# The layer norm's root moved behind the products, products split by operand halves, and filler matmuls between the first real ones

## The chip, the cores and the metric

One Trainium2 chip, eight cores, one program on all of them. Two cores share a sequence of 1024 rows: each computes 512 output rows (4 tiles of 128), and first, for the running sums of the attention, the 512 rows ahead of them (4 prefix tiles, zeros for the first half of a sequence). The cores exchange nothing. The metric is the device time of the slowest core in microseconds, the median of several runs.

## The reference, cut to what matters

```
x = x + 0.5 * ffn(layernorm(x))
x = x + attn(layernorm(x))
x = x + 0.5 * ffn(layernorm(x))

layernorm(x) = (x - mean) / sqrt(var + 1e-5)
ffn(x):  base = x @ W.T + b;  logits = x @ gate_w.T + gate_b
         g = softmax(top2(logits)); delta = the two experts' (x @ A.T) @ B.T, weighted by g
         out = base + delta
attn(x): q, k, v = split(rms(x) @ w_qkv.T); q = rms(q); k = rms(k); w = exp(k)
         y = sigmoid(q) * (cumsum(w * v) / (cumsum(w) + 1e-6))
         u, g = split(y @ w_swiglu.T); out = x + (u * silu(g)) @ w_out.T
rms(x) = x * rsqrt(mean(x * x) + 1.19e-7)
```

All in 32-bit floats, model width 512, hidden width 2048, 8 experts of rank 16.

## The kernel before, in words

Every product is made of three matmuls in the type fp32r: an operand is split into a high half (a copy to fp32r, by ScalarE, `act_hi` L610) and a low half (what is left, by VectorE, `dve_low` L746, or for some weights by GpSimd, L1069), and high x high, high x low and low x high are summed in PSUM (`mm3`, L404).

Stage 1 goes over eight tiles of 128 rows. For each tile n, in the names that the orders use: `st1` takes mean and variance (VectorE, L759), `rstd1` the root and the shift -mean times root (GpSimd, `pool_rstd_shift` L983), `norm1` scales the rows (ScalarE, `act_norm` L641), `T1` transposes them (TensorE), `T1hi` and `T1lo` split them (ScalarE, VectorE). `AG` multiplies with the logits' and the experts' first weights (`pe_lora_a` L430: eight matmuls, four of 272 and four of 136 columns), `WAa` and `WAb` with the two halves of W (six matmuls of 512 columns each), `choice`, `ex` and `gating` choose and weigh the experts, `TG`, `TGhi`, `TGlo` transpose and split the result, `WB` adds the experts' second product (three matmuls). `resid1` adds half of the bias to the rows (GpSimd), `x1` the residual (VectorE). Then `st2`, `rstd2`, `norm2`, `T2`, `T2hi`, `T2lo` do the second layer norm, with the attention's rms folded into the same root, and `K` and `V`, for the last four tiles `Q`, are twelve matmuls each. `ksq`, `kscale`, `kexp` (ScalarE, GpSimd, ScalarE) make exp(rms(k)) and `wv` w times v (VectorE). Prefix tiles are only summed (`accw`, `accv`, GpSimd). `TPW`, `TPV` transpose these sums, `carry` reduces them, and for each of the last four tiles `TW`, `TWV`, `TE` transpose w, wv and exp(-q), `scanw`, `scanv` run the cumulative sums, `den`, `recip`, `ymul`, `yhi`, `ylo` make y.

Stage 2 streams the 16 blocks of the hidden weights (`rec`, a part each for gate, up and down) and runs gate, up and down products on all four tiles. Stage 3, the tail, is the second feed-forward for the four output tiles; its first parts run under the last passes of stage 2.

Weights of stage 1 (`piece` 0 to 9: the logits' and experts' weights, two halves of W, the experts' second weights, and two halves each of K, V, Q) come by DMA into four staging buffers. `hi:n` and `lo:n` split piece n. SyncE issues all transfers, in the order of `SP_STAGE1`; a piece waits for its buffer, x:4 and later for `x1` four tiles back.

The order of the work on every engine is written out by hand in strings (L73 to L108 and L122 to L143): an engine takes its words from left to right, and each word waits on semaphores for what it needs. So a word that waits holds up all behind it on its engine. On TensorE ten matmuls on a zeroed tile stand ahead of the first word (`WARM_UP`, L1128). On ScalarE the start reads `norm1:0 hi:0 norm1:1 T1hi:0 T1hi:1 hi:1`, before and after alike.

Of the kernel before, what the change touches and what calls it, by code (L numbers as in the profile page):

```python
# [1183 lines left out]
```

## Time and profile before

| | us |
|---|---|
| median of three runs (282.88 to 283.22) | 283.08 |
| the profiled execution | 282.75 |
| its span, slowest core (core 5) | 280.9 |
| its spans, all cores | 278.9 to 280.9 |
| TensorE busy | 270.9 |
| VectorE busy | 179.9 |
| ScalarE busy | 107.4 |
| GpSimd busy | 80.4 |

The span runs from the first to the last instruction of a core; the execution's own time is 1.85 us above it. Busy times are those of core 5. A matmul's duration in the trace is longer than its distance to the next one, since they are pipelined: for rates, starts are to be compared. The zeroed matmuls and the transposes are 32-bit and appear as two records for one matmul, or one for one transpose.

### The profile page before, as it was taken

Reading aid. Unit: us, or ns where it says so; the run is one execution under the profiler, and the core shown is the slowest. Engines: PE = TensorE matmul, PEld = TensorE weight load, DVE = VectorE, ACT = ScalarE, POOL = GpSimd, SP = SyncE. Lnnn points to the kernel's source line nnn. Section 1 sums busy time; section 2 is a strip of 40 time slices with the busy share of each in tenths; the row PEclk is TensorE's granted clock in tenths of the full one; section 3 lists DMA queues with packets and bytes.
Section 4 is the critical chain, followed back from the end, with each engine's and each line's share of the span. In section 5 each row is a group of like instructions: output and inputs, shape, how many; then the busy total and the mean of one; then the engine's idle time right before and its main releaser. Section 6 shows DMA issues by size and latency. Waiting matters only on the chain.

```text
span 280.9 us, 4195 instructions; the slowest of 8 cores (278.9 to 280.9 us)
## 1 busy us (share of the span) xinstructions
PE 270.9 (96%) x1452; PEld 231.8 (83%) x1452; DVE 179.9 (64%) x436; ACT 107.4 (38%) x208; POOL 80.4 (29%) x138
## 2 busy tenths in 40 slices
PE   5798999989999999999999999999999999999995
PEld 5676888778888887899888888888899999999883
DVE  2558875555599999997755344455456635775583
...
GB/s 166 284 202 121 187 39 3 53 208 0 3 0 128 96 2 0 0 5 38 145 156 63 53 111 112 112 112 95 46 122 186 2 0 3 0 2 0 0 77 75
DMA packets 5924, 21.13 MB, mean 75 GB/s; under 512 B 784, under 2 KB 912, under 8 KB 5904
## 3 DMA queue, kind: packets, MB, share of 16 engines
...
q14 instruction: 8, 0.07, 0.1%
...
## 4 chain that ended last, share of the span: by engine, by line
PE 81%; DVE 6%; POOL 5%; issue 3%; DMA 2%; ACT 1%; SPq 0%; POOLq 0%; DVEq 0%; ACTq 0%
PE bank_o L405 9%; PE bank_o L407 9%; PE bank_o L406 9%; PE bank_u L405 5%; PE bank_u L407 5%; PE bank_u L406 5%; PE side_b L407 4%; PE side_b L405 4%; PE side_b L406 4%; PE bank_g L405 3%; PE bank_g L406 3%; PE bank_g L407 3%; PE side_a L405 3%; PE side_a L407 3%; PE side_a L406 3%
## 5 line engine op out<-in xcount | busy, mean ns | idle before, releaser
L980 POOL TENSOR_SCALAR ve<-mv 128x1 f32<-128x1 f32 x4 | 0.8, 190 | 138.4 <-DVE mv L766 138.3
L747 DVE TENSOR_TENSOR res<-raw,res 128x512 fp32r<-128x512 f32 (+2 forms) x34 | 24.3, 741 | 3.4 <-ACT res L611 2.8
L611 ACT ACTIVATE h_hi<-hid 128x256 fp32r<-128x256 f32 (+1 forms) x22 | 11.3, 515 | 38.0 <-DVE hid L939 38.0
L611 ACT ACTIVATE res<-raw 128x512 fp32r<-128x512 f32 (+2 forms) x36 | 23.3, 682 | 2.2 <-DMA raw<-resident 2.2
L747 DVE TENSOR_TENSOR h_lo<-hid,h_hi 128x256 fp32r<-128x256 f32 (+1 forms) x22 | 12.0, 546 | 12.8 <-ACT h_hi L611 12.8
L933 DVE SCALAR_TENSOR_TENSOR hid<-hid,bank_g 128x256 f32<-128x256 f32 (+1 forms) x14 | 7.2, 514 | 18.7 <-ACT hid L725 18.6
L646 ACT ACTIVATE norm<-x,shift,rs 128x512 f32<-128x512 f32 x16 | 13.0, 811 | 14.6 <-POOL shift L1000 14.6
L405 PE MATMUL bank_o<-res,xt_hi 128*128 128x512 f32 x40 | 16.9, 423 | 1.0 <-DVE xt_lo L747 1.0
L407 PE MATMUL bank_o<-res,xt_lo 128*128 128x512 f32 x40 | 16.2, 404 | 0.0
L406 PE MATMUL bank_o<-res,xt_hi 128*128 128x512 f32 x40 | 16.1, 402 | 0.0
L933 DVE SCALAR_TENSOR_TENSOR hid<-hid,side_a 128x512 f32<-128x512 f32 (+1 forms) x8 | 4.7, 587 | 17.8 <-ACT hid L725 17.6
L405 PE MATMUL bank_o<-res,h_hi 128*128 128x512 f32 x40 | 15.8, 394 | 0.0
L407 PE MATMUL bank_o<-res,h_lo 128*128 128x512 f32 x40 | 15.7, 392 | 0.0
L406 PE MATMUL bank_o<-res,h_hi 128*128 128x512 f32 x40 | 15.6, 390 | 0.0
L725 ACT ACTIVATE hid<-bank_g 128x256 f32<-128x256 f32 (+1 forms) x14 | 6.4, 460 | 23.4 <-PE bank_g L407 23.4
L764 DVE BATCH_NORM_STATS2 bn<-x 128x6 f32<-128x512 f32 x16 | 11.0, 690 | 4.0 <-DMA x<-x_rows 3.7
L405 PE MATMUL bank_u<-res,xt_hi 128*128 128x512 f32 x32 | 13.0, 406 | 0.1
L405 PE MATMUL side_b<-res,xt_hi 128*128 128x512 f32 x32 | 12.8, 400 | 0.0
L686 ACT ACTIVATE w_tok<-bank_u 128x512 f32<-128x512 f32 x8 | 4.8, 597 | 20.8 <-PE bank_u L407 17.5
L407 PE MATMUL bank_u<-res,xt_lo 128*128 128x512 f32 x32 | 12.5, 392 | 0.0
L407 PE MATMUL side_b<-res,xt_lo 128*128 128x512 f32 x32 | 12.5, 392 | 0.0
L406 PE MATMUL bank_u<-res,xt_hi 128*128 128x512 f32 x32 | 12.5, 389 | 0.0
...
## 6 DMA issues: line engine op xcount, KB each, us to landing
...
```

What stands on the lines that cost most here:

```text
L405: pe.matmul(acc, st_hi, mv_hi, start=start, stop=False)
L406: pe.matmul(acc, st_hi, mv_lo, start=False, stop=False)
L407: return pe.matmul(acc, st_lo, mv_hi, start=False, stop=stop)
L611: act.activation(dst, src, ACT.Copy).then_inc(S[ready], 1)
L646: act.activation(norm[k][:, :], rows, ACT.Identity, bias=shift_of[k][n % 2][:, :], scale=rs_of[k][n % 2][:, k - 1:k]).then_inc(S[f"norm{k} ...
L686: act.activation(w_tok[:, :], K_BANK[:, :], ACT.Square, accum_out=qk_sum["k"][:, :])\
L725: act.activation(hid[:, toks], hidden_banks(p)[0][:, toks], ACT.Tanh, scale=0.5)\
L747: dve.tensor_tensor(lo, src, f32(hi), ALU.subtract).then_inc(S[ready], 1)
L764: o(dve.bn_stats(bn6[:, :], rows))
L933: dve.scalar_tensor_tensor(out=hid[:, toks], in0=hid[:, toks], scalar=1.0, in1=gate[:, toks], op0=ALU.add, op1=ALU.mult).then_inc(S["gate_ ...
L980: o(pool.tensor_scalar(ve[:, 0:1], mv[:, 1:2], LN_EPS, 1.0, ALU.add, ALU.mult))
```

## The change

Three things at once, and new orders on all engines that go with them.

1. The rows are no longer scaled by the root before the transposes. `norm1`, `norm2` give mean - x (ScalarE, scale -1), in the tail x - mean (VectorE), and wait only for the statistics. The root is applied where a product is read: to the logits (`choice`), to the feed-forward's product (`x1`, `x3`), to v (`wv`). For k and q, whose rms cancels it, only the epsilon in `kscale`, `qscale` is scaled. GpSimd's small instructions change with it: the third one of `rstd1` makes root and half root with sign in place of the shift, `rstd2` has two more and one less, `kscale` gets a sign change, `qscale` loses one.
2. A product of three matmuls for each block of the contraction becomes words by halves: `Whh` (high x high, four matmuls), `Whl`, `Wlh`; for tile 0 (and Q of tile 4) further cut in `a` and `b`, the halves of the weights. Each waits only for the halves that it reads. `AG` becomes `AGh` and `AGl`, `WB` becomes `WBh` and `WBl`. The number of matmuls and their columns stay.
3. The ten matmuls on zeros become nine words `warm` of two matmuls, five ahead of `T1:0`, two ahead of `T1:1`, one each ahead of `AGh:0` and `AGh:1`.

The transfer of the constants is cut in two: the identity (64 KB) alone where both were, the rest later; pieces 1 and 2 go ahead of x:2 and of the bias.

```
-WARM_UP = 10
+LOW_WEIGHTS_LAST = {"W": (0, 1), "K": (0,), "V": (0,), "Q": (PRE,)}
 PE_STAGE1 = (
-    "T1:0 T1:1 AG:0 AG:1 T1:2 WAa:0 TG:0 WAa:1 WAb:0 WB:0 TG:1 WAb:1 WAa:2 WB:1 T2:0 AG:2 WAb:2 T1:3 K:0  "
...
+    "warm:0 warm:1 warm:2 warm:3 warm:4 T1:0 warm:5 warm:6 T1:1 warm:7 AGh:0 warm:8 AGh:1 AGl:0 AGl:1 Whha:0  "
+    "Whhb:0 Wlha:0 Wlhb:0 Whh:1 TG:0 Whla:0 Whlb:0 Wlh:1 WBh:0 T1:2 WBl:0 Whl:1 AGh:2 TG:1 Whh:2 WBh:1 WBl:1  "
+    "T2:0 AGl:2 Whl:2 Wlh:2 T1:3 Khha:0 Khhb:0 Klha:0 Klhb:0 AGh:3 Whh:3 TG:2 T2:1 AGl:3 Khla:0 Whl:3 WBh:2  "
+    "WBl:2 T1:4 Vhha:0 Vhhb:0 Vlha:0 Khlb:0 Wlh:3 TG:3 AGh:4 Vlhb:0 Whh:4 Vhla:0 T2:2 Vhlb:0 Khh:1 WBh:3  "
+    "Khl:1 WBl:3 Klh:1 AGl:4 Whl:4 Vhh:1 Vhl:1 T1:5 Wlh:4 TG:4 Khh:2 Khl:2 WBh:4 WBl:4 Vlh:1 Klh:2 AGh:5  "
...
 DVE_STAGE1 = (
...
+    "st1:0 st1:1 lo:0 T1lo:0 T1lo:1 lo:1 choice:0 gating:0 st1:2 choice:1 gating:1 TGlo:0 st1:3 x1:0 st2:0  "
...
 POOL_STAGE1 = (
...
+    "rstd1:0 rstd1:1 lo:2 lo:3 bias:0 resid1:0 resid1:1 rstd1:2 rstd1:3 resid1:2 lo:4 lo:6 resid1:3 resid1:4  "
+    "rstd2:0 kscale:0 rstd1:4 rstd1:5 accw:0 rstd2:1 rstd2:2 kscale:1 resid1:5 accv:0 lo:8 accw:1 rstd2:3  "
...
 SP_STAGE1 = (
-    "x:0 x:1 const:0 piece:0 bias:0 x:2 gbias:0 piece:1 piece:2 piece:3 piece:4 x:3 piece:5 piece:6 piece:7  "
-    "x:4 x:5 piece:8 piece:9 x:6 x:7 rec:0 rec:1")
+    "x:0 x:1 ident:0 piece:0 piece:1 piece:2 gbias:0 const:0 x:2 piece:3 bias:0 x:3 piece:4 piece:5 piece:6  "
+    "x:4 piece:7 x:5 piece:8 piece:9 x:6 x:7 rec:0 rec:1")
...
+        def pe_product(pe, k, n, acc, o, kind, kts=range(KT), stop=False):
+
+            tok, weight = KIND[kind]
+            part = xt(k, n)[tok]
             for kt in kts:
-                a, b = o + kt * D, o + (kt + 1) * D
-                cols = slice(kt * P, (kt + 1) * P)
-                last = mm3(pe, acc, hi[:, cols], lo[:, cols], res_hi[:, a:b], res_lo[:, a:b],
-                           kt == 0, stop and kt == KT - 1)
+                last = pe.matmul(acc, part[:, kt * P:(kt + 1) * P], res[:, weight, o + kt * D:o + (kt + 1) * D],
+                                 start=kind == "hh" and kt == 0, stop=stop and kt == KT - 1)
...
         def act_norm(act, k, n, rows):
 
-            act.wait_ge(S[f"rstd{k}"], n + 1)
+            act.wait_ge(S[f"stats{k}"], n + 1)
             if n:
                 act.wait_ge(S[f"t_done{k}"], n)
-            act.activation(norm[k][:, :], rows, ACT.Identity, bias=shift_of[k][n % 2][:, :],
-                           scale=rs_of[k][n % 2][:, k - 1:k]).then_inc(S[f"norm{k}"], 1)
+            act.activation(norm[k][:, :], rows, ACT.Identity, bias=mv_of[k][n % 2][:, 0:1],
+                           scale=-1.0).then_inc(S[f"norm{k}"], 1)
...
+            dve.wait_ge(S[f"rstd{SET[k]}"], n + 1)
+            scale = scale_of[k][n % 4][:, 0:1]
+            dve.scalar_tensor_tensor(out=lg[k][:, :], in0=b[:, ER:AG], scalar=scale, in1=gbias[:, :],
+                                     op0=ALU.mult, op1=ALU.add).then_inc(order, 1)
...
-                dve.scalar_tensor_tensor(out=x1[:, :], in0=w_bank(1, n)[:, :], scalar=0.5, in1=x0[n % len(x0)][:, :],
+                dve.scalar_tensor_tensor(out=x1[:, :], in0=w_bank(1, n)[:, :], scalar=scale_of[1][n % 4][:, 1:2],
...
-                dve.tensor_tensor(wv_tok[:, :], w_tok[:, :], V_BANK[:, :], ALU.mult).then_inc(S["wv_ready"], 1)
+                dve.wait_ge(S["rstd2"], n + 1)
+                dve.scalar_tensor_tensor(out=wv_tok[:, :], in0=V_BANK[:, :], scalar=scale_of[2][n % 4][:, 0:1],
+                                         in1=w_tok[:, :], op0=ALU.mult, op1=ALU.mult).then_inc(S["wv_ready"], 1)
...
-                o(pool.tensor_scalar(qk_ms[k][:, :], qk_sum[k][:, :], 1.0 / D, RMS_EPS, ALU.mult, ALU.add))
+                pool.wait_ge(S["rstd2"], n + 1)
...
+                o(pool.tensor_scalar(qk_ms[k][:, :], qk_sum[k][:, :], 1.0 / D, scale_of[2][n % 4][:, 1:2],
+                                     ALU.mult, ALU.add))
...
+                    pool.tensor_scalar(k_neg[:, :], qk_r[k][:, :], -1.0, 1.0, ALU.mult, ALU.mult)\
+                        .then_inc(S["k_scale"], 1)
```

## Rows read from the trace of the kernel before

**Rows 1.** The page's head and section 1: busy us (share), instructions.
```profile
span 280.9 us, 4195 instructions; the slowest of 8 cores (278.9 to 280.9 us)
...
PE 270.9 (96%) x1452; PEld 231.8 (83%) x1452; DVE 179.9 (64%) x436; ACT 107.4 (38%) x208; POOL 80.4 (29%) x138
```

**Rows 2.** In order of time, core 5: start, duration, engine, line, operation [idle before].
```profile
1.30 3.98 PE L1128 MATMUL bank_g<-w_acc 128*128 128x128 f32 x20 [1.30 <-POOL minus_half L1096]
...
4.51 0.18 DVE L766 BATCH_NORM_AGGREGATE mv<-bn 128x2 f32<-128x6 f32 x1
...
6.17 0.81 ACT L646 ACTIVATE norm<-x,shift,rs 128x512 f32<-128x512 f32 x1 [4.16 <-POOL shift L1000]
...
7.12 0.63 PE L411 MATMUL bank_o<-const,norm 128*128 128x128 f32 x4 [1.84 <-ACT norm L646]
...
7.66 0.66 ACT L611 ACTIVATE res<-raw 128x544 fp32r<-128x544 f32 x1 [0.68 <-DMA raw<-resident]
...
9.07 1.12 PE L411 MATMUL side_b<-const,norm 128*128 128x128 f32 x4 [1.32 <-ACT norm L646]
...
10.37 0.57 PE L438 MATMUL bank_o<-res,xt_hi 128*128 128x272 f32 x1 [0.18 <-DVE xt_lo L747]
...
12.27 0.43 PE L438 MATMUL bank_u<-res,xt_hi 128*128 128x272 f32 x1
...
12.32 1.06 ACT L611 ACTIVATE res<-raw 128x1024 fp32r<-128x1024 f32 x1 [1.50 <-DMA raw<-resident]
...
15.03 0.79 PE L405 MATMUL bank_o<-res,xt_hi 128*128 128x512 f32 x1
...
26.34 0.60 PE L411 MATMUL bank_g<-const,norm 128*128 128x128 f32 x4
```

**Rows 3.** In order of time, core 5, TensorE at 57 us.
```profile
57.24 0.66 PE L411 MATMUL bank_g<-const,norm 128*128 128x128 f32 x4 [1.17 <-ACT norm L646]
```

**Rows 4.** In order of time, core 5, TensorE, twelve matmuls apart.
```profile
34.80 0.39 PE L405 MATMUL side_b<-res,xt_hi 128*128 128x512 f32 x1
...
37.54 0.39 PE L405 MATMUL bank_u<-res,xt_hi 128*128 128x512 f32 x1
```

**Rows 5.** Stretches, core 5: us, PE, PEld, DVE, ACT, POOL busy, PEclk, DMA, GB/s.
```profile
10.00:15.00 5.00, 4.82 (x21) 4.30 (x20) 3.77 (x14) 3.18 (x5) 3.15 (x5) 0.50 0.91 285
...
15.00:20.00 5.00, 5.00 (x18) 3.95 (x17) 2.66 (x18) 2.07 (x5) 3.61 (x2) 0.69 0.60 156
```

**Rows 6.** The same view, core 5, 4.5 to 5 us.
```profile
4.50:5.00 0.50, 0.50 (x6) 0.50 (x6) 0.49 (x2) 0.00 (x0) 0.14 (x1) 1.00 0.32 22
```

**Rows 7.** Core 7: a stretch, then in order of time.
```profile
15.00:20.00 5.00, 4.88 (x21) 3.85 (x22) 3.33 (x21) 1.61 (x4) 4.50 (x3) 1.00 0.53 154
...
25.05 0.60 PE L411 MATMUL bank_g<-const,norm 128*128 128x128 f32 x4
```

**Rows 8.** Groups of VectorE: count | busy us, mean ns | idle before.
```profile
L813 DVE SCALAR_TENSOR_TENSOR bank_o<-const,bank_o 128x8 f32<-128x8 f32 x7 | 1.6, 235 | 0.0
...
L881 DVE TENSOR_TENSOR wv_tok<-w_tok,side_b 128x512 f32<-128x512 f32 x8 | 5.4, 681 | 1.1 <-PE side_b L407 1.1
```

**Rows 9.** Groups of ScalarE and GpSimd, core 5, same columns.
```profile
L686 ACT ACTIVATE w_tok<-bank_u 128x512 f32<-128x512 f32 x8 | 4.8, 597 | 20.8 <-PE bank_u L407 17.5 <-DVE wv_tok L881 3.3
...
L1037 POOL TENSOR_SCALAR k_ms<-k_sum 128x1 f32<-128x1 f32 x8 | 1.5, 191 | 9.9 <-ACT w_tok L686 9.9
...
L1038 POOL TENSOR_TENSOR k_r<-k_ms,minus_half 128x1 f32<-128x1 f32 x8 | 4.4, 549 | 0.7
...
L1069 POOL TENSOR_TENSOR res<-skip,res 128x1024 fp32r<-128x1024 f32 x2 | 4.8, 2380 | 1.7 <-ACT res L611 1.7
```

**Rows 10.** A stretch of core 5, columns as in rows 5.
```profile
80.00:100.00 20.00, 20.00 (x104) 16.67 (x104) 19.34 (x47) 8.36 (x18) 8.70 (x20) 1.00 0.23 79
```

**Rows 11.** In order of time, core 5, the end of stage 1.
```profile
127.83 0.42 DVE L747 TENSOR_TENSOR y_lo<-w_acc,y_hi 128x256 fp32r<-128x256 f32 x1
...
129.54 0.22 PE L405 MATMUL bank_g<-y_hi,rec_hi 128*128 128x128 f32 x1
```

More of the change, by code:

```diff
@@ L119 @@
 PE_UNDER = {17: "T:0",
-            18: "AG:0 T:1",
-            19: "AG:1",
+            18: "AGh:0 AGl:0 T:1",
+            19: "AGh:1 AGl:1",
             20: "TG:0",
-            21: "WAa:0 TG:1"}
-DVE_UNDER = {16: "x2:0 st:0 norm:0 x2:1",
-            17: "st:1 Tlo:0 norm:1",
+            21: "Whh:0 TG:1"}
+DVE_UNDER = {16: "x2:0 st:0 x2:1 norm:0",
+            17: "st:1 norm:1 Tlo:0",
             18: "Tlo:1 choice:0",
@@ L134 @@
 PE_TAIL = (
-    "WAa:1 WAb:0 WAb:1 T:2 WB:0 WB:1 T:3 AG:2 WAa:2 AG:3 WAa:3 TG:2 WAb:2 TG:3 WB:2 WAb:3 WB:3")
+    "Whl:0 Wlh:0 Whh:1 WBh:0 T:2 WBl:0 Whl:1 T:3 Wlh:1 AGh:2 AGl:2 AGh:3 Whh:2 AGl:3 WBh:1 Whl:2 TG:2 Wlh:2  "
+    "WBh:2 Whh:3 WBl:1 TG:3 WBl:2 Whl:3 Wlh:3 WBh:3 WBl:3")
 DVE_TAIL = (
-    "TGlo:1 x2:2 st:2 x2:3 norm:2 st:3 norm:3 Tlo:2 x3:0 x3:1 Tlo:3 choice:2 gating:2 choice:3 gating:3  "
-    "TGlo:2 x3:2 TGlo:3 x3:3")
+    "x2:2 x2:3 st:2 st:3 norm:2 norm:3 TGlo:1 x3:0 Tlo:2 Tlo:3 choice:2 gating:2 choice:3 TGlo:2 gating:3  "
+    "x3:1 x3:2 TGlo:3 x3:3")
 ACT_TAIL = (
@@ L208, in build_program @@
         ve_of = {k: [sb(f"ve{k}_{i}", [P, 2]) for i in range(2)] for k in (1, 2)}
-        rs_of = {k: [sb(f"rs{k}_{i}", [P, 2]) for i in range(2)] for k in (1, 2)}
-        shift_of = {k: [sb(f"shift{k}_{i}", [P, 1]) for i in range(2)] for k in (1, 2)}
+        rs_of = {1: [sb(f"rs1_{i}", [P, 2]) for i in range(2)]}
+        rs_of[2] = [sb(f"rs2_{i}", [P, 2]) for i in range(4)]
+        scale_of = {1: [sb(f"scale1_{i}", [P, 2]) for i in range(4)], 2: [sb(f"scale2_{i}", [P, 2]) for i in range(4)]}
         for k in TAIL:
@@ L501, in pe_stage1 @@
                     pe.wait_ge(S["carry_order"], 1)
-                pe_from_x(pe, 2, n, V_BANK[:, :], O_V).then_inc(S["v_done"], 1)
-            elif name == "Q":
-                if m == 0:
-                    res_wait(pe, RES)
+            elif matrix == "Q":
                 if m > 0:
                     pe.wait_ge(S["eq_ready"], m)
-                pe_from_x(pe, 2, n, Q_BANK[:, :], O_Q).then_inc(S["q_done"], 1)
+        def pe_stage1(pe, name, n):
+            m = n - PRE
+            if name == "warm":
+                if n == 0:
+                    pe.wait_ge(S["const_ready"], 1)
+                for _ in range(2):
+                    pe.matmul(T2_BANK[:, 0:P], w_acc[:, 0:P], w_acc[:, 0:P], start=True, stop=True)
+            elif name == "T1":
+                if n == 0:
+                    pe.wait_ge(S["ident_loaded"], 16)
+                pe_transpose_norm(pe, 1, n)
+            elif name == "AGh":
+                if n > 1:
+                    pe.wait_ge(S["gated1"], n if n > 2 else 1)
+                if m > 2:
+                    pe.wait_ge(S["cumwv_ready"], m - 2)
+                if n == 0:
+                    pe.wait_ge(S["res_hi_ready"], 1)
+                    piece_lo_wait(pe, 0)
+                pe_lora_a_hi(pe, 1, n)
+            elif name == "AGl":
+                pe_lora_a_lo(pe, 1, n)
+            elif name[0] in "WKVQ" and name[1:3] in KIND:
+                matrix, kind, half = name[0], name[1:3], name[3:]
+                kts = {"": range(KT), "a": range(KT // 2), "b": range(KT // 2, KT)}[half]
+                if kind == "hh" and half in ("", "a"):
+                    pe_bank_free(pe, matrix, n)
+                if n == 0 or n == PRE and matrix == "Q":
+                    piece = {"W": 1, "K": 4, "V": 6, "Q": 8}[matrix] + (half == "b")
+                    if kind == "hh":
+                        pe.wait_ge(S["res_hi_ready"], piece + 1)
+                    elif kind == "hl":
+                        piece_lo_wait(pe, piece)
+                k = 1 if matrix == "W" else 2
+                if kind == "hh":
+                    pe.wait_ge(S[f"xt_hi{k}"], n + 1)
+                elif kind == "lh":
+                    pe.wait_ge(S[f"xt_lo{k}"], n + 1)
+                o = {"W": O_W, "K": O_K, "V": O_V, "Q": O_Q}[matrix]
+                acc = {"W": w_bank(1, n), "K": K_BANK, "V": V_BANK, "Q": Q_BANK}[matrix]
+                final = kind == last_kind(matrix, n) and half in ("", "b") and matrix != "W"
+                last = pe_product(pe, k, n, acc[:, :], o, kind, kts, final)
+                if final:
+                    last.then_inc(S[{"K": "k_done", "V": "v_done", "Q": "q_done"}[matrix]], 1)
+            elif name == "TG":
+                if m > 1:
+                    pe.wait_ge(S["cumw_ready"], m - 1)
+                pe_lora_t(pe, 1, n)
+            elif name == "WBh":
+                if n == 0:
+                    pe.wait_ge(S["res_hi_ready"], 4)
+                    piece_lo_wait(pe, 3)
+                pe_lora_b(pe, 1, n, 0)
+            elif name == "WBl":
+                pe_lora_b(pe, 1, n, 1)
+            elif name == "T2":
+                pe_transpose_norm(pe, 2, n)
@@ L790, in dve_choice @@
             dve.wait_ge(order, base + 1)
-            dve.tensor_tensor(lg[k][:, :], lg[k][:, :], b[:, AG + ER:2 * AG], ALU.add).then_inc(order, 1)
+            dve.scalar_tensor_tensor(out=lg[k][:, :], in0=b[:, AG + ER:2 * AG], scalar=scale, in1=lg[k][:, :],
+                                     op0=ALU.mult, op1=ALU.add).then_inc(order, 1)
             dve.wait_ge(order, base + 3)
@@ L1124, in _ @@
         def _(pe):
-            pe.wait_ge(S["const_ready"], 1)
-            for _ in range(WARM_UP):
-                pe.matmul(T2_BANK[:, 0:P], w_acc[:, 0:P], w_acc[:, 0:P], start=True, stop=True)
-            pe.wait_ge(S["const_loaded"], 16)
             for name, n in fixed(PE_STAGE1):
```

201 lines of the change are left out of this document (98 added, 103 removed), and 47 rows, old and new, of tables (ACT_STAGE1, DVE_STAGE1, PE_STAGE1, POOL_STAGE1).

## The prediction

> **What bounds the kernel now.** I read the head and the first section of the profile's page, then the instructions in order of time, TensorE's above all, then stretches with the granted clock. TensorE is busy 270.9 of 280.9 us, and the eight cores end within 2 us of one another [rows 1]. In the order of time the gaps of TensorE sit almost all in the first 25 us: the ten matmuls on zeros end at 5.28 us, the transposes of tile 0 start at 7.12, those of tile 1 at 9.07, the first logits product at 10.37, the first product with W at 15.03. Tile 0 of the second layer norm is transposed at 26.34 [rows 2]. After that one wait stands out, 1.17 us at 57.24 [rows 3]. Otherwise product follows product: twelve matmuls of 512 columns take 37.54 - 34.80 = 2.74 us, 0.228 each [rows 4]. So a microsecond won before 26.34 reaches the end, unless another engine then fails to keep up; one won on VectorE, ScalarE or GpSimd alone is worth nothing.
>
> Inside the first 20 us the clock also costs. Core 5, the slowest, has a granted clock of 0.50 (1.2 GHz) from 10 to 15 us and 0.69 on the mean from 15 to 20, so 0.50 until about 18.1 [rows 5]; two idle pieces, ahead of 7.12 and of 9.07, went before. A logits product took 12.27 - 10.37 = 1.90 us there [rows 2]; half of that, 0.95, is what I use at 2.4 GHz.
>
> **The start, step by step.** The layer norm's root leaves the path of the transposes. Now: statistics end at 4.51 + 0.18 = 4.69, GpSimd makes root and shift, ScalarE subtracts from 6.17 for 0.81, TensorE starts at 7.12, 0.14 after it [rows 2]. After: ScalarE starts at about 4.8, ends at 5.6, T1:0 starts at 5.75, 1.4 earlier. It does not pass on. ScalarE still does hi:0 ahead of norm1:1, and hi:0 waits for the transfer of piece 0: 7.66 [rows 2]. That transfer now has 64 KB of constants ahead of it in place of 132, and the stretch from 4.5 to 5 us in which the queue moves only 22 GB/s [rows 6] may go with the long constant rows. Bounds: 0 and 1.0 us earlier; I take 0.4, so 7.25. Then hi:0 0.66, norm1:1 0.8, and T1:1 at 8.7 in place of 9.07.
>
> What gains is what follows. AGh:0 needs only the high half of the transposed tile, not the low half that VectorE makes; it can go at about 9.2. warm:7 (four records, 0.1 to 0.2 us each by the 20 in 3.98 us [rows 2]) stands in front: 9.7. Next, the W products: now piece 1 reaches ScalarE at 12.32 and TensorE waits for its low half until 15.03 [rows 2]. In SP's new order pieces 1 and 2 go ahead of bias and x:2, 512 KB earlier; at the 285 GB/s of that stretch [rows 5] that is 1.8 us, and the shorter constants come on top. And with products split by operand halves, Whha:0 needs hi:1 alone. hi:1 can then run from 9.4 to 10.5, before TensorE is through the logits products.
>
> Work of TensorE from 9.7 to T2:0: 34 matmuls of 512 columns (W of tiles 0 and 1, 24; B of both, 6; Whh:2, 4) at 0.228 is 7.8; 2.7 logits products at 0.95, 2.6; T1:2 0.44; two gate transposes and warm:8, 0.5. Sum 11.3, so 21.0 if nothing waits. Two things do. The gate chain on VectorE (lo:1, choice, gating, st1:2, choice:1, gating:1, TGlo:0) ends near 18, and WBl:0 stands behind it; following the queues by their rows I get T2:0 at 22.0. Second, the clock. Filler or not, TensorE stands idle from about 7.1 to 8.7, waiting for T1:1's operand; if the clock falls on the slowest core and comes back near 14.5 (my guess: earlier than the 18.1 of now, as TensorE has work without a break sooner), half of the 4.8 us from 9.7 is lost, 2.4, and T2:0 is at 24.4. On core 7, whose record shows 1.00 from 15 to 20, T2:0 came at 25.05 against 26.34 [rows 2, 7]: a price of 1.3 us for core 5's slow stretch in this order. I take 22.5. At T2:0 the new order has done four matmuls of W for tile 2 in place of six (-0.46), but AGh:2 too (+0.7): 0.25 us more of the rest is done. Gain at the start: 26.34 - 22.5 + 0.25 = 4.1, between 2.2 (24.4) and 5.5 (21.0).
>
> The Trainium skill, "TensorE: Matmul & The Clock Gate", on the HAM clock gate: the clock starts low, rises after sustained work and falls after idleness. By that rule filler between the first products keeps the clock up, and T2:0 would be at the early end, 22.0; the rows agree that idle pieces preceded the fall, and do not show whether gaps of 1.6 us with filler between them are short enough.
>
> The same skill, "DMA: Bandwidth & Descriptors", Bandwidth, gives 0.95 us for a transfer of 64 KB against 6.15 for 1 MB. By it const split in two small transfers would cost the queue about a microsecond more in all, which speaks against the split; the half that matters here is the first alone, and the second lies behind piece 2.
>
> **The wait at 57.24.** T2:3 waits for the ScalarE subtraction, this for GpSimd's root and shift, which stand behind three residual sums and a piece of weights in GpSimd's queue. The subtraction now waits for the statistics only: 1.17 us go [rows 3]. Nothing else is late there by more than that. Bounds 0 and 1.2; I take 1.2.
>
> **What is added.** VectorE: the two logit sums become scalar_tensor_tensor; such an instruction on 8 columns takes 235 ns [rows 8], so an addition of under 0.24 us for each of the two, more likely 0.08; 12 tiles. wv_tok changes form on 512 columns, 681 ns as tensor_tensor [rows 8]; I take the other form at the same, bounds 0 and 0.24 as above. x1, choice and wv now wait for the root as well. For x1 GpSimd's queue must have passed rstd1:n; it stands ahead of resid1:n, for which x1 waits anyway. GpSimd: kscale gets a third instruction, rstd2 two more, each 191 ns by the k_ms row [rows 9], and they wait about 0.2 us for one another: near 0.4 us per tile of K, 0.4 per tile of rstd2. This lies on a loop that the change tightens: Kn must be squared, scaled, exponentiated before K's bank is free for Kn+1. Square 0.60 [rows 9] and its accumulator, 0.2 more by estimate; GpSimd 0.19 + 0.55 [rows 9] and 0.4 + 0.2 for the new instruction and gaps; the exponential, of the square's size, 0.7: some 2.7 us together. In the new order of TensorE 4.5 to 5.6 us of other work (sums of 0.228 per matmul) lie between the end of one K and the next Khh, so 1.8 us are spare for GpSimd to be busy with something else; a piece of weights takes 2.38 there [rows 9]. I take 0.3 us of new stalls in total; bounds 0 and 2.5 (one such piece in the way once).
>
> VectorE's dense stretch: 19.34 of 20 us between 80 and 100 [rows 10], and it runs so until the last low half of y, begun 127.83, while TensorE reaches the first product that needs it at 129.54 [rows 11]: 127.83 + 0.42 leaves 1.3 us spare. The stretch begins when TensorE transposes the prefix sums; its work is the same set plus some 0.3 us, and TensorE's work behind that point grows by 0.7. So it moves forward with TensorE and does not take the gain back.
>
> Stage 2 and the tail keep their work. In the tail DVE's subtraction no longer waits for the root, where TensorE did not wait for it. Nothing there.
>
> **Sum**, against the profiled execution: 282.75 - 4.1 - 1.2 + 0.3 = 277.75. The median of the runs is 283.08, 0.33 higher, so **278.1 us**.
>
> **Rivals.**
> A fast start without any new stall: T2:0 at 21.0 to 22.0 and everything behind it dense: 283.08 - 5.5 - 1.2 = 276.4. For it: the densely packed TensorE behind 26 us. Against: idle from 7.1 to 8.7.
>
> The clock falls and filler delays real work: T2:0 at 24.4, gain 2.2 + 1.2 - 0.3: 280.0. For it: T1:1 still sits behind a transfer; the slowest of eight cores counts. Against: filler at 6 us and products from 9.7 on.
>
> The start does not do what it says: piece 1 and 2 arrive no sooner, AG and W as now, only the wait at 57.24 and about 1 us at the first logits product go: 280.9. Against it: the queue works its transfers off in order of issue, and 512 KB move.
>
> Slower than before: the K loop on GpSimd becomes the bound. If each of seven passes costs 1.2 us over its 4.5 to 5.6 us, 8.4 come on and 5.0 go: 286.5. It decides from 0.7 us per pass on. For it: GpSimd gets more instructions, 2.38 us pieces stand among them, and kscale waits for rstd2 too. Against: rstd2:n stands ahead of kscale:n anyway, and the transposes no longer wait for this queue at all.
>
> **Chances.** Forecast (277 to 279.3) 0.52, the fast start 0.15, clock lost 0.18, start unchanged 0.08, GpSimd bound 0.07; about 0.2% (0.6 us) is what a measurement of this kernel can tell from none. Faster than 282.5: all of the first three, most of the fourth: 0.91; within 0.2% 0.03; slower 0.06. The range runs from 275.9, the fast start with a little more, to 280.9: it leaves out the slower cases and the edges.
>
> **What would show it.** In the changed profile T1:0 near 5.8, T1:1 near 8.7, AGh:0 near 9.7, T2:0 near 22.5, no wait for an ACT norm after it, TensorE dense from there, its last matmul about 5 us earlier than now. Wrong if: the granted clock is 0.50 beyond 15 us on the slowest core (second rival), TensorE waits for w_tok of ScalarE ahead of Khh (the slower case), or waits for y_lo at the end of stage 1 (VectorE did not move forward).

## The result, and the profile after

The changed kernel takes 279.07 us (278.74 to 279.48, four runs) against 283.15 of the kernel before beside it (282.88 to 283.88): a ratio of 0.985, interval 0.983 to 0.988. Forecast were 278.1, in a range of 275.9 to 280.9. The profiled execution is the slowest of the four, 279.48; its slowest core is core 3. Three executions of the experiments below, at over 308 us with one die at a lower clock, are left out of their medians.

The page's head, section 1, and the granted clock of section 2 (40 equal slices), after:

```profile
span 277.6 us, 4277 instructions; the slowest of 8 cores (276.4 to 277.6 us)
...
PE 270.3 (97%) x1468; PEld 231.4 (83%) x1468; DVE 180.6 (65%) x436; ACT 106.9 (38%) x208; POOL 84.1 (30%) x158
...
PEclk9999999999999999999999999999999999999999
```

TensorE's busy time is that of before [rows 1], the span 3.3 us shorter: idle and slow time went, not work. The granted clock does not fall in the start on any core. In order of time, core 3 (start, duration, engine, line, operation, idle before and what ended it):

```profile
4.90 0.72 ACT L704 ACTIVATE norm<-x,mv 128x512 f32<-128x512 f32 x1 [2.90 <-DVE mv L825]
7.14 1.12 PE L424 MATMUL bank_o<-const,norm 128*128 128x128 f32 x4 [1.20 <-DMA const<-consts]
8.05 1.91 PE L508 MATMUL bank_g<-w_acc 128*128 128x128 f32 x8
8.23 0.66 ACT L669 ACTIVATE res<-raw 128x544 fp32r<-128x544 f32 x1 [2.61 <-DMA raw<-resident]
8.79 0.70 ACT L704 ACTIVATE norm<-x,mv 128x512 f32<-128x512 f32 x1
9.76 1.02 PE L424 MATMUL side_b<-const,norm 128*128 128x128 f32 x4
10.97 0.75 PE L457 MATMUL bank_o<-res,xt_hi 128*128 128x272 f32 x4
11.30 1.05 ACT L669 ACTIVATE res<-raw 128x1024 fp32r<-128x1024 f32 x1
13.37 1.15 PE L438 MATMUL bank_o<-res,xt_hi 128*128 128x512 f32 x4
23.07 0.60 PE L424 MATMUL bank_g<-const,norm 128*128 128x128 f32 x4
```

And T1:1 on core 7:

```profile
8.82 0.66 PE L424 MATMUL side_b<-const,norm 128*128 128x128 f32 x4 [0.86 <-ACT norm L704]
```

Core 3's rows are norm1:0, T1:0, warm:5 and 6, hi:0, norm1:1, T1:1, AGh:0, hi:1, Whha:0 and T2:0; against [rows 2] T2:0 moved from 26.34 to 23.07. Four things are to be seen. The subtraction is done at 5.62, but T1:0 now waits for the transfer of the identity. T1:1 starts later than before (9.76 against 9.07), since ScalarE stands before hi:0 until piece 0 has landed. And yet the first W product starts at 13.37 in place of 15.03, and behind it TensorE waits only once, 0.20 us for TGlo:0 at 19.41, and the clock is full, in the stretch that was at 0.50 and 0.69 [rows 5]:

```profile
10.00:15.00 5.00, 5.00 (x35) 4.73 (x34) 3.79 (x13) 3.11 (x5) 1.62 (x1) 1.00 0.99 300
15.00:20.00 5.00, 4.80 (x24) 3.69 (x23) 4.58 (x22) 1.27 (x4) 4.92 (x5) 1.00 0.84 206
```

The fourth: on core 3 TensorE was slow until about 10.5 us, although its record has 1.00 there. T1:0, warm:5 and 6, and T1:1 take 1.12, 1.91 and 1.02 us; on core 7 T1:1 takes 0.66. That costs core 3 some 0.5 us: from hi:0 to T2:0 it needs 14.84, and cores 0, 5, 6 and 7 need 14.27 to 14.31.

How the 3.27 us come about, core 5 of before against core 3 of after: the first logits product starts 0.60 later (10.97 against 10.37); from there to the first W product it is 2.40 in place of 4.66, as the logits products run at the full clock and T1:2 stands behind; from W to T2:0 it is 9.70 in place of 11.31. Before, TensorE ran at the lower clock until about 18.1, and stood 0.96 us in the last part. From the trace of before, core 5, T1:2 and that wait:

```profile
14.14 1.11 PE L411 MATMUL bank_o<-const,norm 128*128 128x128 f32 x4
...
24.18 0.47 PE L405 MATMUL bank_o<-res,xt_hi 128*128 128x512 f32 x1 [0.96 <-DVE xt_lo L747]
```

Of the other cores, four have no identity wait and start T1:0 at 5.73 to 5.83; hi:0 starts at 6.82 to 7.88, T1:1 at 8.14 to 9.21, T2:0 at 21.70 to 22.60. Before, T2:0 was at 24.34 to 26.34. The span less T2:0 is 254.5 to 254.7 us on each core before and 254.5 to 254.8 after. So behind T2:0 the change gave nothing in sum, although the wait of [rows 3] is gone (T2:3 starts at 55.05 without one). What took back the gain, core 3:

```profile
95.08 1.26 POOL L1098 TENSOR_SCALAR skip_ab<-mv,rs 128x1 f32<-128x1 f32 x1
96.37 0.81 ACT L769 ACTIVATE skip<-x,skip_ab 128x512 f32<-128x512 f32 x1 [1.68 <-POOL skip_ab L1098]
97.09 0.26 ACT L669 ACTIVATE gt_hi<-bank_o 128x128 fp32r<-128x128 f32 x1
97.39 0.50 PE L476 MATMUL bank_o<-res,gt_hi 128*128 128x512 f32 x1 [1.04 <-ACT gt_hi L669]
```

TensorE's WBh:7 waits 1.04 us, on every core, for the gate's high half (TGhi:7), behind `skip:6` in ScalarE's queue; skip:6 waits for the last of GpSimd's small instructions, which took 1.26 us. In the kernel before, TGhi:7 stood ahead of skip:6; the change put it behind.

Rows for single points of the forecast: K's product waiting for ScalarE's exponential, the end of stage 1, the last matmul, and four groups (count | busy us, mean ns | idle before).

```profile
47.74 1.43 PE L438 MATMUL bank_u<-res,xt_hi 128*128 128x512 f32 x5 [0.19 <-ACT w_tok L748]
...
125.81 0.42 DVE L805 TENSOR_TENSOR y_lo<-w_acc,y_hi 128x256 fp32r<-128x256 f32 x1
126.74 0.22 PE L418 MATMUL bank_g<-y_hi,rec_hi 128*128 128x128 f32 x1
...
274.00 0.40 PE L480 MATMUL bank_o<-res,gt_lo 128*128 128x512 f32 x1
...
L946 DVE SCALAR_TENSOR_TENSOR wv_tok<-side_b,scale,w_tok 128x512 f32<-128x512 f32 x8 | 6.0, 748 | 5.4 <-PE side_b L438 3.3 <-POOL wv_acc L1127 2.1
L930 DVE SCALAR_TENSOR_TENSOR x<-bank_o,scale,x 128x512 f32<-128x512 f32 x6 | 4.5, 748 | 0.2
L847 DVE SCALAR_TENSOR_TENSOR lg<-bank_o,scale,gbias 128x8 f32<-128x8 f32 x7 | 1.6, 224 | 2.0 <-PE bank_o L465 1.7 <-POOL scale L1052 0.3
L1107 POOL TENSOR_SCALAR k_ms<-k_sum,scale 128x1 f32<-128x1 f32 x8 | 2.1, 265 | 7.9 <-ACT w_tok L744 7.9
```

The same groups and the last matmul in the trace of before, core 5:

```profile
277.38 0.40 PE L407 MATMUL bank_o<-res,gt_lo 128*128 128x512 f32 x1
...
L867 DVE SCALAR_TENSOR_TENSOR x<-bank_o,x 128x512 f32<-128x512 f32 x6 | 4.1, 689 | 2.0 <-PE bank_o L407 1.9
L786 DVE TENSOR_TENSOR lg<-bank_o,gbias 128x8 f32<-128x8 f32 x7 | 1.1, 162 | 2.0 <-PE bank_o L438 1.8
```

The account, core 5 of before to core 3 of after: T2:0 3.27 earlier, 0.25 more work done by then, 1.17 of the old wait gone; 1.04 and 0.19 of new waits come on. That is 3.46 earlier by the account, and the last matmul is 277.38 - 274.00 = 3.38 earlier.

### The profile page after: what moved, and what is told of

The parts are those of the page before. It is cut to its first block, busy times and chain, and to the rows that moved or that the text cites. A ratio compares the mean times of both kernels' runs of the same rounds, so it can differ in the third digit from the quotient of the medians.

```text
span 277.6 us, 4277 instructions; the slowest of 8 cores (276.4 to 277.6 us)
## 1 busy us (share of the span) xinstructions
PE 270.3 (97%) x1468; PEld 231.4 (83%) x1468; DVE 180.6 (65%) x436; ACT 106.9 (38%) x208; POOL 84.1 (30%) x158
## 4 chain that ended last, share of the span: by engine, by line
PE 80%; POOL 7%; DVE 4%; issue 4%; DMA 2%; ACT 1%; SPq 0%; POOLq 0%; DVEq 0%; ACTq 0%
PE bank_o L438 6%; PE bank_o L418 5%; PE bank_o L419 5%; PE bank_o L420 5%; PE bank_u L438 5%; PE side_b L438 4%; PE side_a L438 4%; PE bank_g L418 3%; PE bank_g L420 3%; PE bank_g L419 3%; PE bank_u L418 3%; PE bank_u L420 3%; PE bank_u L419 3%; PE side_a L420 2%; PE side_a L418 2%
## 5 line engine op out<-in xcount | busy, mean ns | idle before, releaser
L669 ACT ACTIVATE h_hi<-hid 128x256 fp32r<-128x256 f32 (+1 forms) x22 | 11.3, 515 | 34.8 <-DVE hid L1005 33.2
L438 PE MATMUL bank_o<-res,xt_hi 128*128 128x512 f32 x80 | 22.4, 402 | 0.0
L704 ACT ACTIVATE norm<-x,mv 128x512 f32<-128x512 f32 x16 | 11.6, 722 | 16.1 <-DVE mv L825 16.0
L438 PE MATMUL side_b<-res,xt_hi 128*128 128x512 f32 x64 | 17.4, 404 | 0.1
L438 PE MATMUL bank_u<-res,xt_hi 128*128 128x512 f32 x64 | 17.2, 400 | 0.2 <-ACT w_tok L748 0.2
L438 PEld LDWEIGHTS bank_o<-res,xt_hi 128*128 128x128 f32 x80 | 14.3, 189 | 2.6
L438 PEld LDWEIGHTS bank_u<-res,xt_hi 128*128 128x128 f32 x64 | 11.6, 188 | 2.8 <-ACT w_tok L748 0.5
L438 PEld LDWEIGHTS side_b<-res,xt_hi 128*128 128x128 f32 x64 | 11.4, 188 | 2.5 <-DVE wv_tok L946 0.4
L438 PE MATMUL side_a<-res,xt_hi 128*128 128x512 f32 x48 | 13.2, 397 | 0.0
L805 DVE TENSOR_TENSOR rec_lo<-raw,rec_hi 128x512 fp32r<-128x512 f32 x18 | 11.7, 682 | 0.3
L418 PE MATMUL bank_g<-y_hi,res 128*128 128x256 f32 (+1 forms) x36 | 11.6, 322 | 0.0
```

The lines of the kernel that those rows point to most:

```text
L418: pe.matmul(acc, st_hi, mv_hi, start=start, stop=False)
L438: last = pe.matmul(acc, part[:, kt * P:(kt + 1) * P], res[:, weight, o + kt * D:o + (kt + 1) * D], start=kind == "hh" and kt == 0, stop=st ...
L669: act.activation(dst, src, ACT.Copy).then_inc(S[ready], 1)
L704: act.activation(norm[k][:, :], rows, ACT.Identity, bias=mv_of[k][n % 2][:, 0:1], scale=-1.0).then_inc(S[f"norm{k}"], 1)
L805: dve.tensor_tensor(lo, src, f32(hi), ALU.subtract).then_inc(S[ready], 1)
```

## The experiments

Each is the changed kernel with one edit, timed against the kernel before on the same chip. The reference for all is 279.07, ratio 0.985; "T2:0" is given over the eight cores and was 21.70 to 23.07. Stretch rows have the columns of [rows 5].

**The filler.** The four words between the first real products are left out; the five ahead of T1:0 stay.

```
-    "... warm:4 T1:0 warm:5 warm:6 T1:1 warm:7 AGh:0 warm:8 AGh:1 AGl:0 ...
+    "... warm:4 T1:0 T1:1 AGh:0 AGh:1 AGl:0 ...
```

> The changed kernel without the four filler words between the first real products (warm:5 to warm:8); the ten matmuls on zeros ahead of T1:0 stay. Theory: the filler keeps the clock up. Without it the granted clock of most cores falls to 0.50 at 7.5 to 9 us as in the kernel before and comes back between 14 and 18, T2:0 moves from 21.7-23.1 to 23.5-24.5, time 280.3 to 281.0. Rival: products without a break from about 9 us keep it up by themselves; then the filler only stands in the way (0.6 us ahead of AGh:0 and 0.4 ahead of AGh:1), T2:0 stays or comes up to 0.8 earlier, time 278.3 to 279.1.

279.73 us (279.50 to 281.02), ratio 0.990 (0.986 to 0.994): between theory and rival. T2:0 comes at 21.15 to 21.38 on four cores, where the changed kernel's best is 21.70. That is not a price of the filler: piece 0 was there earlier (hi:0 at 6.41 to 7.16 against 6.82 to 8.23), and from T1:1 to T2:0 the five cores whose clock holds need 13.05 to 13.97 us, those of the changed kernel 12.95 to 14.46. The best version below has the filler in and T2:0 from 21.09. What the filler costs where the clock holds is therefore not shown. What it prevents is: the clock fell on three cores, 1, 4 and 5. Core 1, the slowest, from 5 to 15 us:

```profile
5.00:10.00 5.00, 3.29 (x20) 2.75 (x19) 2.37 (x5) 3.10 (x6) 1.61 (x5) 0.89 0.92 271
10.00:15.00 5.00, 5.00 (x18) 4.31 (x17) 3.18 (x14) 2.16 (x4) 2.38 (x1) 0.50 0.94 297
```

Its T1:0 (5.61) and T1:1 (7.92, after 1.71 us of idle time) are earlier than core 3's above, and its T2:0 is at 23.03 all the same. From T1:1 to T2:0 it needs 15.11, 1 to 2 us more than the cores whose clock holds. Over the four executions, 18 of 32 cores have a mean clock under 0.997, in the changed kernel none of 32 (in the best version 11 of 72). The metric is the slowest core, so leaving the filler out costs some 0.7 us (279.73 against 279.07); the intervals of the two ratios overlap, so the size is less sure than the rows.

**The root's wait, first try.** ScalarE waits for the root besides the statistics, for tiles 0 and 1, then for tiles 0 to 3; the root is still applied behind the products.

```
             act.wait_ge(S[f"stats{k}"], n + 1)
+            if k == 1 and n < 2:
+                act.wait_ge(S["rstd1"], n + 1)
```

> The changed kernel with the wait for the root put back ahead of the subtraction of tiles 0 and 1 alone (the root still isn't used there). Theory: taking the root out of the very first path is worth next to nothing, as T1:1 stands behind the transfer of piece 0: T1:0 1.2 to 1.5 us later (about 7.1), T1:1 unchanged near 8.8, T2:0 within 0.5 us, time 279.0 to 279.5. Rival: it is what the gain at the start comes from: T2:0 1.4 later, 280.5.

> The same wait put back for tiles 0 to 3. Theory: the root's removal pays where GpSimd's queue stands in the way: the roots of tiles 2 and 3 come behind two pieces of weights, the bias and two residual sums, at 20.4 to 22.6 us, while the subtractions ran at 16.9 and 20.5; so T1:2 comes 4 us later, and T2:0 with it by 3 to 4: time 282 to 283. Rival: TensorE has other words to do and loses under 1 us: below 280.

281.85 us (0.996, 0.994 to 0.998) and 287.19 (1.015, 1.012 to 1.017), both far above what I had given. Neither tells the price of the wait alone, for ScalarE's start of the first shows something else:

```profile
6.40 1.28 ACT L706 ACT_TABLE_LOAD   x1 [6.40 <-POOL scale L1054]
```

In the changed kernel this load starts at 0.72, under the transfers. With one wait more in front it stands behind a wait: T1:0 at 7.88 to 8.56 in the first of the two. The Trainium skill, "ScalarE: Activation LUTs", What ACT_TABLE_LOAD costs, gives some 1283 ns for the load; the row agrees. That it can land behind the wait is what the row adds.

**The root's wait, clean.** The wait is replaced, not added; the root follows the statistics anyway.

```
-            act.wait_ge(S[f"stats{k}"], n + 1)
+            act.wait_ge(S["rstd1" if k == 1 and n < 2 else f"stats{k}"], n + 1)
```

> In e2_root_wait_first2 the added wait also moved ScalarE's table load (1.28 us) behind it, to 6.40 us from 0.72, so most of its loss may be that. Here the wait for the root takes the place of the wait for the statistics in the same instruction, for tiles 0 and 1, and the table load should be back at 0.72. Theory: the first root was not on the path that counts: T1:0 near 7.1, T1:1 0 to 0.4 later, T2:0 within 0.5 us of the changed kernel's, time 279.0 to 279.6. Rival: the first root is worth its full 1.3 us: 280.3 to 280.8.

279.42 us (0.987, 0.986 to 0.989), T1:0 at 6.60 to 7.33, T2:0 at 21.39 to 22.98. Nearly all of the earlier T1:0 is lost again and the time moves by 0.35 us, which the intervals can't tell from nothing: T1:1 waits for ScalarE behind hi:0, and hi:0 for piece 0. The first root was hidden. A part of the 0.35 may be the clock: it fell on core 6, the slowest, behind a wait of 2.00 us ahead of T1:0 and with the filler behind it (0.59 from 7.5 to 10 us).

The same for tiles 0 to 3 (`n < 4`).

> The same for tiles 0 to 3. Theory: subtraction of tile 2 waits for a root that stands in GpSimd's queue behind two pieces of weights, the bias and two residual sums; ScalarE stands before norm1:2 and holds TGhi:0 behind it, TensorE waits about 4.4 us at WBh:0: 283.5 to 285, the 287.2 of e2b_root_wait_first4 less the table load and some of the clock. Rival: the table load was what started that: below 281.

285.9 us (1.010, 1.008 to 1.012), slower than the kernel before, and about 1 us above what I had given. Core 0: ScalarE, GpSimd and TensorE in order of time, then a stretch.

```profile
13.62 2.49 POOL L1140 TENSOR_TENSOR res<-skip,res 128x1024 fp32r<-128x1024 f32 x1 [6.03 <-ACT res L669]
...
21.84 0.72 ACT L704 ACTIVATE norm<-x,mv 128x512 f32<-128x512 f32 x1 [6.41 <-POOL scale L1052]
22.87 0.77 PE L476 MATMUL bank_o<-res,gt_hi 128*128 128x512 f32 x1 [4.29 <-ACT gt_hi L669]
...
20.00:25.00 5.00, 2.13 (x7) 1.86 (x8) 1.92 (x8) 1.07 (x3) 1.53 (x4) 0.62 0.01 5
```

The root of tile 2 stands behind two weight pieces, the bias and two residual sums in GpSimd's queue. ScalarE waits 6.41 us for it with the gate's high half behind, TensorE 4.29 us, and the clock falls on top. So the waits removed at tiles 2 and 3 are worth 6.5 us in this order. That is not a gain over the kernel before, whose GpSimd order had rstd1:2 ahead of the weight pieces; it is what lets the new order put them first.

**The use of the halves.** AGh of tiles 0 and 1 waits for the low half of the transposed tile as well, and the high x high products of W's first tile for the low half of their weights.

```
-            pe.wait_ge(S[f"xt_hi{SET[k]}"], n + 1)
+            pe.wait_ge(S[f"xt_lo{SET[k]}" if n < 2 else f"xt_hi{SET[k]}"], n + 1)
...
+                        if matrix == "W":
+                            piece_lo_wait(pe, piece)
```

> The changed kernel with AGh:0, AGh:1 waiting for the low half of the transposed tile too, and Whha:0, Whhb:0 for the low half of their piece of W (the words and the orders stay). Theory: the split by halves pays as TensorE starts W of tile 0 before GpSimd has made the low half of piece 2 (15.87 us on core 3, Whhb:0 ran from about 14): AGh:0 0.2 to 0.6 later, Whhb:0 2 us later, T2:0 0.8 to 2 later, time 279.9 to 281. Rival: the words behind wait for VectorE's gate chain anyway and hide it: within 0.3 us of the changed kernel.

282.3 us (0.998, 0.997 to 1.000), T2:0 at 23.27 to 25.94. More than the 279.9 to 281 that I gave it. Core 5, GpSimd, TensorE, and a stretch:

```profile
13.05 2.35 POOL L1142 TENSOR_TENSOR res<-skip,res 128x1024 fp32r<-128x1024 f32 x1 [5.94 <-ACT res L671]
15.49 0.72 PE L438 MATMUL bank_o<-res,xt_hi 128*128 128x512 f32 x2 [2.75 <-ACT res L671]
...
15.00:20.00 5.00, 4.50 (x13) 3.54 (x14) 0.88 (x5) 0.97 (x2) 4.83 (x6) 0.66 0.70 212
```

The wait at 15.49 is put down to ScalarE, but what came last was GpSimd's low half of piece 2, done at 13.05 + 2.35 = 15.40. On the three cores where the clock held, behind waits of 1.45 to 2.28 us, T2:0 is at 23.27 to 23.59; on the five where it fell, behind waits of 1.86 to 2.75, at 24.89 to 25.94. So of 3.9 us on the slowest core (25.94 against the 22.0 in the middle of after) some 1.4 are the wait and up to 2.5 the clock and a longer wait together, an estimate. The Trainium skill, "TensorE: Matmul & The Clock Gate", on the HAM clock gate, has the clock fall after idleness; the trace agrees for five cores, and on three it stayed, with the wait in the same place.

**The transfers.** Bias, x:2 and the constants go ahead of pieces 1 to 3 again; the identity stays apart.

```
-    "x:0 x:1 ident:0 piece:0 piece:1 piece:2 gbias:0 const:0 x:2 piece:3 bias:0 x:3 piece:4 piece:5 piece:6  "
+    "x:0 x:1 ident:0 piece:0 bias:0 x:2 gbias:0 const:0 piece:1 piece:2 piece:3 x:3 piece:4 piece:5 piece:6  "
```

> The changed kernel with the bias, x:2 and the constants back ahead of pieces 1 to 3 in SyncE's order. Theory: pieces 1 and 2 come 1.8 to 2.5 us later (hi:1 at 12.5 to 13.5 in place of 10 to 11.3), TensorE stands before Whha:0 for 1.5 to 2 us at a time at which the clock can fall, T2:0 1.5 to 2.5 later: 280.5 to 281.8. Rival: ScalarE's queue sets hi:1, not the transfer: within 0.5 us of the changed kernel.

282.68 us (0.999, 0.997 to 1.001); I had given 280.5 to 281.8. T2:0 at 22.81 to 26.51. Core 7:

```profile
12.17 1.06 ACT L669 ACTIVATE res<-raw 128x1024 fp32r<-128x1024 f32 x1 [2.76 <-DMA raw<-resident]
...
13.27 0.73 PE L438 MATMUL bank_o<-res,xt_hi 128*128 128x512 f32 x2 [1.76 <-ACT res L669]
15.03 1.22 PE L438 MATMUL bank_o<-res,xt_hi 128*128 128x512 f32 x2 [1.03 <-ACT res L669]
...
15.00:20.00 5.00, 4.97 (x12) 3.90 (x13) 2.63 (x14) 1.62 (x4) 4.86 (x4) 0.50 0.72 195
```

Pieces 1 and 2 are split about 1.5 us later (hi:1 at 10.8 to 12.2 against 9.4 to 11.3), TensorE waits twice in front of W, and the clock falls on five cores (T2:0 at 24.31 to 26.51; on the three others 22.81 to 23.65). Without the new order of these transfers nothing of the gain that can be measured is left.

**Old orders on all engines**, with the root behind the products and the products by halves kept. No filler between real products, transfers as before (the identity and the other constants both ahead of piece 0), AGh and AGl of a tile together, Whh, Wlh, Whl together.

```
-    "warm:0 warm:1 warm:2 warm:3 warm:4 T1:0 warm:5 warm:6 T1:1 warm:7 AGh:0 warm:8 AGh:1 AGl:0 AGl:1 Whha:0  "
...
+    "warm:0 warm:1 warm:2 warm:3 warm:4 T1:0 T1:1 AGh:0 AGl:0 AGh:1 AGl:1 T1:2 Whha:0 Wlha:0 Whla:0 TG:0 "
...
```

> The root moved and the products by halves, but all engines' orders as before (each old word replaced by its halves, hh, then the two others; ten zeroed matmuls first; the constants ahead of piece 0; rec as before). Theory: the new instructions alone bring little, the orders that they allow bring the most: W of tile 0 still waits for its pieces, the clock falls again, the wait at 57 us shrinks by 1.2: T2:0 at 25 to 26.5, time 281.3 to 282.3. Rival: the root and the halves bring the gain by themselves: T2:0 below 24, time below 280.

282.4 us (0.999, 0.997 to 1.001). Core 2, TensorE, and a stretch:

```profile
10.03 0.75 PE L426 MATMUL side_b<-const,norm 128*128 128x128 f32 x4 [3.15 <-ACT norm L706]
...
10.00:15.00 5.00, 4.97 (x27) 4.76 (x28) 4.16 (x13) 3.87 (x7) 4.15 (x6) 0.66 0.99 315
```

T1:0 is early (5.76), T1:1 late, and behind the gap, 3.15 us here and 2.19 or more elsewhere, the clock falls on all eight cores. T2:0 is at 23.71 to 25.46 all the same, 0.6 to 0.9 earlier than before; but the span less T2:0 is 254.9 to 255.9, longer than before. The wait of [rows 3] is gone and another of 0.75 to 1.19 us stands near it on every core. Core 0, ScalarE's exponential (kexp:2) waiting for GpSimd, and WB of tile 4, whose gate's high half stands behind it:

```profile
57.03 0.69 ACT L750 ACTIVATE w_tok<-bank_u,k_neg 128x512 f32<-128x512 f32 x1 [3.88 <-POOL k_neg L1117]
57.94 0.50 PE L478 MATMUL bank_o<-res,gt_hi 128*128 128x512 f32 x1 [1.17 <-ACT gt_hi L671]
```

In the old orders the edits to the arithmetic are worth nothing that can be measured. The counterpart was not run: the kernel before with the new transfers and the filler alone. How much of the gain would come without the edits to the arithmetic is open.

**The new wait at 97 us.** Two words change places.

```
-    "norm2:6 T2hi:6 skip:6 TGhi:7 yhi:4 ...
+    "norm2:6 T2hi:6 TGhi:7 skip:6 yhi:4 ...
```

> The changed kernel with one swap in ScalarE's order: TGhi:7 ahead of skip:6. Theory: the wait of 1.04 us at 97.4, which every core shows, comes from TGhi:7 standing behind skip:6, which waits for GpSimd's skip_ab; it goes, nothing else is late by more than 0.2, and 1.0 us reach the end: 278.0 to 278.3. Rival: VectorE, 97% busy from 100 us on, takes it back, TensorE waits for it at 110 to 130: within 0.3 us of the changed kernel.

278.15 us (0.9835, 0.982 to 0.985), T2:0 at 21.19 to 22.39. Core 5, ScalarE and TensorE:

```profile
93.94 0.27 ACT L669 ACTIVATE gt_hi<-bank_o 128x128 fp32r<-128x128 f32 x1
95.72 0.82 ACT L769 ACTIVATE skip<-x,skip_ab 128x512 f32<-128x512 f32 x1 [1.51 <-POOL skip_ab L1098]
...
95.45 0.48 PE L476 MATMUL bank_o<-res,gt_hi 128*128 128x512 f32 x1
```

No idle time stands before the product now. The span less T2:0 is 253.5 to 253.7 on all cores, 1.0 less than after: the wait's full length reaches the end. The time is 0.9 lower. This is the best version found.

**The identity earlier.** On top of that, the identity goes ahead of x:1; then also without warm:7 and warm:8.

```
-    "x:0 x:1 ident:0 piece:0 ...
+    "x:0 ident:0 x:1 piece:0 ...
```

> The swap of e4_gate_before_skip, and the identity's transfer second, ahead of x:1 (SP: x:0 ident:0 x:1 piece:0). Theory: on the slowest core of the changed kernel the first transpose waited 1.2 us for the identity (7.14 in place of 5.7), and its T2:0, 23.07, was the latest of the eight; the wait goes on every core, the spread of T2:0 narrows to 21.2 to 22.4: 277.6 to 278.1, 0.1 to 0.5 under e4. Rival: T1:1 waits for hi:0 and piece 0 in any case; then nothing: 278.0 to 278.3.

> e8_best without warm:7 and warm:8, the filler that stands right ahead of the logits products; warm:5 and warm:6, in the idle piece before T1:1, stay. Theory: those two words cost 0.4 us each where the operands are there already, and the work behind them keeps the clock as well as they do: T2:0 0.3 to 0.8 earlier, the clock as in e8, time 277.2 to 277.8. Rival: the clock falls on one or two cores, as in e1_no_filler, and the slowest core loses 1 us: 278.6 to 279.5.

279.59 us (0.986, 0.984 to 0.988) and 279.29 (0.987, 0.984 to 0.989): over a microsecond worse than with the identity third, and outside both ranges that I gave the first. T1:0 is at 5.4 to 6.3 on all cores but that is covered, as with the root. Of the first, core 3, ScalarE and TensorE:

```profile
8.70 0.66 ACT L669 ACTIVATE res<-raw 128x544 fp32r<-128x544 f32 x1 [3.08 <-DMA raw<-resident]
...
10.02 0.80 PE L424 MATMUL side_b<-const,norm 128*128 128x128 f32 x4 [2.15 <-ACT norm L704]
```

Piece 0 is split at 8.54 us or later on three cores, T1:1 follows at 9.86 to 10.06, and core 3 has a clock of 0.66 from 10 to 15 us and T2:0 at 24.31. Was that the order, or luck? The best version was run once more.

> The changed kernel with the gate's high half ahead of skip:6 alone, measured a second time, in five rounds. With the identity's transfer ahead of x:1 the same kernel took 279.6 us, 1.4 more than this one had. Theory, the order of the transfers made that: with the identity third the high half of piece 0 starts at 6.1 to 8.3 us on all cores here again, the transposes of tile 1 by 9.8, and the time is 277.9 to 278.5, ratio to the kernel before 0.982 to 0.985. Rival, the landing of piece 0 spreads from run to run whatever the order, and the 278.15 was luck: piece 0 is read at 8.5 us or later on two or more cores, a core has its T2:0 at 23.5 or later, and the time is 279.0 to 279.7, ratio 0.986 to 0.988.

278.19 us (0.983, 0.981 to 0.985). Piece 0 is split at 6.72 to 7.34 on all cores, T1:1 starts at 8.04 to 8.66, T2:0 at 21.09 to 22.00. So the rival falls: it is the order. The two kernels with the identity second have hi:0 at 6.87 to 8.80, nine of their sixteen cores at 8.1 or later; the two profiles of the best version have 6.11 to 7.42 on sixteen. Some spread is left with the identity third as well: in the eight profiles that have it so and the table load at 0.72, two of 64 cores have hi:0 at 8.1 or later (8.23 on core 3 of after, 8.57 in the root's wait for tiles 0 to 3). Why moving 64 KB from behind x:1 to ahead of it delays what comes behind both was not found: the bytes ahead of piece 0 are the same. With warm:7 and warm:8 out as well the clock fell on two cores, to 0.56 on core 0, whose T2:0 is at 24.82.

## Why the prediction came out as it did

The forecast mechanism holds in the main, and the total was 0.97 us low: two terms were mis-sized, and one reading of the trace was wrong.

- **The reading of 15.03.** The forecast has TensorE wait for the low half of piece 1 until 15.03. On core 5 it did not: from 10.37 to 15.03 it had no idle time, two logits products and T1:2 (14.14, above) at the lower clock filled it, and the low half was ready just then. So early pieces alone would have gained nothing there; they pay only with the logits products at the full clock and in front.
- **T1:0 at 5.75.** Held on four cores (5.73 to 5.83), missed on the others: the identity's transfer, which the step left out, ends their waits at 6.06 to 6.18, and at 7.14 on the slowest. "It does not pass on" held; putting the root's wait back for tiles 0 and 1 moved 0.35 us.
- **hi:0 at 7.25 (bounds 6.66 to 7.66), T1:1 at 8.7.** The middle of the cores is there (7.5 and 8.9); the slowest was at 8.23 and 9.76, outside the bounds. The step took one core's landing of piece 0; the landings of eight cores spread over 1.4 us, and the latest counts.
- **AGh:0 at 9.7, hi:1 from 9.4.** 10.97 and 11.30 on core 3, 9.68 and 10.01 on core 7. Late with T1:1, but the sequence held: the W product follows the logits without a gap on six cores, with one of 0.56 and 0.36 us on two. Taking either the early pieces or the early halves away costs 3.2 to 3.6 us.
- **T2:0 at 22.5, a start gain of 4.1.** 23.07; with the 0.25 that was counted, 3.5. This term failed by 0.6 us in the profiled execution. hi:0 is 0.98 later than taken there; from hi:0 to T2:0 it took 14.84, where the forecast, with its allowance for the clock, has 15.25. Some 0.5 of the 14.84 are the slow first 10.5 us of that core. On the middle core T2:0 is at 22.0, as the queues gave.
- **The wait at 57.24.** Gone, 1.2 as forecast.
- **New stalls, 0.3.** 1.04 + 0.19 on the slowest core: this term failed by 0.9 us, and was inside its bounds of 0 and 2.5. The step placed them in the K loop, where 0.19 came. What came is of the same kind, ScalarE behind GpSimd's small instructions, at `skip:6`, whose chain I did not follow; the word order `skip:6 TGhi:7` was in the diff. The swap gives 0.9 us back.
- **VectorE.** The logit sums are 0.06 longer each, as the likelier value of 0.08 said. x1, of whose duration nothing was said, and wv, taken at nothing, are 0.06 and 0.07 longer (748 ns against 689, above, and 681 [rows 8]). That costs nothing: the dense stretch did move forward with TensorE, and y's last low half ends at 126.23, 0.5 us ahead of the stage's first product, where 1.3 were spare [rows 11].
- **The rivals.** The clock did not fall in the changed kernel, so the second rival, T2:0 at 24.4, is out; what is left of it is the slow first 10.5 us of core 3. The experiments show that it was near: behind waits of TensorE of 1.1 to 3.2 us ahead of 16 us the clock fell on some cores. What the prediction takes from the Trainium skill, "TensorE: Matmul & The Clock Gate", on the HAM clock gate, that the clock starts low, agrees with the pace of the first zeroed matmuls (ten in 3.85 to 4.64 us, where four of them, warm:5 and 6, take 1.06 later), and not with the record, which has 1.00 there. GpSimd as the bound of the K loop: out in the new order, where the one wait for w_tok is 0.19 us. The fast start without new stalls is half there: T2:0 at 21.70 to 22.60 on seven cores, the stalls as told.

The sum with the measured terms: 282.75 - 3.5 - 1.2 + 1.2 = 279.25, and the profiled execution took 279.48; by the last matmul it is 279.37. Two of the forecast's own sums are off without weight: the start gain's upper bound comes to 5.6, not 5.5, and the K loop's terms to 2.8, not 2.7.

That account is of one execution each, and the one after is the slowest of its four. By the medians (283.15 to 279.07) the gain is 4.1, not 3.3. If the time from T2:0 to the end is 254.5 to 254.8 us in the three other executions too, as it is on all sixteen cores here, T2:0 on their slowest cores (spans of 276.9, 277.2 and 277.3) was at 22.1 to 22.8, an estimate. Then the start gain was about as forecast, and nearly the whole 0.97 is the term of the new stalls.
